# Two selective scans in a fused model block: the last group of four states taken in halves, with zero products placed before the third group's sums

## The edit

In both Mamba blocks, for the last group only: VectorE scans states 0 and 1, multiplies them by C, scans states 2 and 3, and multiplies these by C one at a time. Before, it scanned all four at once and multiplied them in two pieces. TensorE's sum of the last two states is split into one wait and one product for each. After the sums of the second group, TensorE now also runs 6 zero products (128x128 by 128x512, bf16) into bank 0, which is free once its values are copied, before it waits for the third group's products.

```diff
--- before.py
+++ after.py
@@ -198,7 +198,8 @@
                      **{k: SPLITS[0] for k in ("high", "second", "third", "high_ps", "second_ps")}, "c_ps": 2,
                      "b_ps": SPLITS[0], "parts_ps": 1,
                      **{k: len(POOL_GROUPS) for k in ("b_copied", "pool_driven")}, "driven": NCH - len(POOL_GROUPS),
-                     **{k: NCH for k in ("b_ready", "c_ready", "decays", "scanned")}, "summed": 2 * NCH, "read": NCH + 1}
+                     **{k: NCH for k in ("b_ready", "c_ready", "decays")}, "scanned": NCH + 1, "summed": 2 * NCH + 1,
+                     "read": NCH + 2}
         MB = sems("mb", MB_COUNTS)
 
         def nth(s, name, n):
@@ -439,10 +440,10 @@
                 ins = spread(pe, s, which, PER * g + j, two_banks(at)[:, j, :])
             ins.then_inc(MB[("b_ready", "c_ready")[which]], 1)
 
-        def sum_states(pe, s, g, half):
-
-            pe.wait_ge(MB["read"], nth(s, "read", g + 1 + (half if g == NCH - 1 else 0)))
-            for j in range(PER // 2 * half, PER // 2 * (half + 1)):
+        def sum_states(pe, s, g, states, reads):
+
+            pe.wait_ge(MB["read"], nth(s, "read", reads))
+            for j in states:
                 ins = pe.matmul(bank(MAMBA_BANK["y"]), W["ident"], read[g][:, j, :], start=False, stop=(g == NCH - 1 and j == PER - 1))
             ins.then_inc(MB["summed"], 1)
 
@@ -484,14 +485,20 @@
             spread_group(pe, s, 1, 1, C_BANK[1])
             pe.wait_ge(m["b_copied"], nth(s, "b_copied", 1))
             spread_group(pe, s, 0, 3, B_BANK[3])
-            sum_states(pe, s, 0, 0)
+            sum_states(pe, s, 0, (0, 1), 1)
             spread_group(pe, s, 1, 2, C_BANK[2])
-            sum_states(pe, s, 0, 1)
+            sum_states(pe, s, 0, (2, 3), 1)
             pe.wait_ge(m["read"], nth(s, "read", 2))
             spread_group(pe, s, 1, 3, C_BANK[3])
-            for g in range(1, NCH):
-                for half in range(2):
-                    sum_states(pe, s, g, half)
+            sum_states(pe, s, 1, (0, 1), 2)
+            sum_states(pe, s, 1, (2, 3), 2)
+            pe.wait_ge(m["b_copied"], nth(s, "b_copied", 2))
+            keep_warm(pe, B_BANK[3], 6)
+            sum_states(pe, s, 2, (0, 1), 3)
+            sum_states(pe, s, 2, (2, 3), 3)
+            sum_states(pe, s, 3, (0, 1), 4)
+            sum_states(pe, s, 3, (2,), 5)
+            sum_states(pe, s, 3, (3,), 6)
 
         def combine_pe(pe):
 
@@ -942,6 +949,15 @@
             dve.wait_ge(m["dt"], nth(s, "dt", 1))
             dve.scalar_tensor_tensor(dtu[:], minus_dt[:], -1.0, u[:], ALU.mult, ALU.mult).then_inc(m["dtu"], 1)
 
+        def scan_dve(dve, g, states):
+            flat = state[g][:, states, :].rearrange("p j t -> p (j t)")
+            dve.tensor_tensor_scan(flat, decay[g][:, states, :].rearrange("p j t -> p (j t)"), flat, 0.0, ALU.mult,
+                                   ALU.add).then_inc(MB["scanned"], 1)
+
+        def read_dve(dve, g, states):
+            dve.tensor_tensor(read[g][:, states, :], state[g][:, states, :], two_banks(C_BANK[g])[:, states, :],
+                              ALU.mult).then_inc(MB["read"], 1)
+
         def mamba_scan_dve(dve, s):
             m = MB
             driven = 0
@@ -956,17 +972,22 @@
                     driven += 1
                     dve.wait_ge(m["driven"], nth(s, "driven", driven))
                 dve.wait_ge(m["decays"], nth(s, "decays", g + 1))
-                flat = state[g].rearrange("p j t -> p (j t)")
-                dve.tensor_tensor_scan(flat, decay[g][:].rearrange("p j t -> p (j t)"), flat, 0.0, ALU.mult,
-                                       ALU.add).then_inc(m["scanned"], 1)
-                dve.wait_ge(m["scanned"], nth(s, "scanned", g + 1))
-                dve.wait_ge(m["c_ready"], nth(s, "c_ready", g + 1))
-                parts = 2 if g == NCH - 1 else 1
-                for j in range(parts):
-                    states = slice(PER // parts * j, PER // parts * (j + 1))
-                    dve.tensor_tensor(read[g][:, states, :], state[g][:, states, :], two_banks(C_BANK[g])[:, states, :],
-                                      ALU.mult).then_inc(m["read"], 1)
-            dve.wait_ge(m["summed"], nth(s, "summed", 2 * NCH))
+                if g < NCH - 1:
+                    scan_dve(dve, g, slice(0, PER))
+                    dve.wait_ge(m["scanned"], nth(s, "scanned", g + 1))
+                    dve.wait_ge(m["c_ready"], nth(s, "c_ready", g + 1))
+                    read_dve(dve, g, slice(0, PER))
+
+            last = NCH - 1
+            scan_dve(dve, last, slice(0, 2))
+            dve.wait_ge(m["scanned"], nth(s, "scanned", NCH))
+            dve.wait_ge(m["c_ready"], nth(s, "c_ready", NCH))
+            read_dve(dve, last, slice(0, 2))
+            scan_dve(dve, last, slice(2, 4))
+            dve.wait_ge(m["scanned"], nth(s, "scanned", NCH + 1))
+            read_dve(dve, last, slice(2, 3))
+            read_dve(dve, last, slice(3, 4))
+            dve.wait_ge(m["summed"], nth(s, "summed", 2 * NCH + 1))
             dve.tensor_tensor(y2[:], bank(MAMBA_BANK["y"]), sz[:], ALU.mult).then_inc(m["y2"], 1)
 
         def negate_dve(dve, r, k, count):
```

## The computation

```python
a = exp(dt[..., None] * A)                 # decay, per row and state
bx = dt[..., None] * B[:, None, :] * u[..., None]
def step(h, inp):
    h = a_t * h + b_t
    y = einsum('bdn,bn->bd', h, c_t)       # sum over the 16 states
    return (h, y)
y = ys + u * D
y = y * silu(z)
return y @ W_outp.T
```

## The kernel as it stood

| | before |
|---|---|
| median of 3 runs | 155.21 us (154.91 to 156.06) |
| span of the profiled execution, slowest core (core 3) | 153.7 us |
| spans of the other cores in it | 150.9 to 153.1 us |
| mean granted TensorE clock, core 3 | 0.857 |
| TensorE matmul busy | 120.1 us (78%) |
| VectorE busy | 105.5 us (69%) |
| ScalarE busy | 77.3 us (50%) |
| GpSimd busy | 38.4 us (25%) |
| the scans (8 of them), VectorE | 21.1 us |
| the sums over states (64 instructions, two for each state), TensorE | 18.8 us |

### One profiled run, no edit

The page is one execution under the profiler, slowest core; times in us unless marked ns, Lnnn a source line. Parts: engine busy times, 40 slices in busy tenths (PEclk is TensorE's granted clock), DMA queues, the critical chain, the costliest instruction groups (busy, mean ns, idle before and its releaser), DMA issues.

```text
span 153.7 us, 1706 instructions; the slowest of 8 cores (150.9 to 153.7 us)
## 1 busy us (share of the span) xinstructions
PE 120.1 (78%) x504; PEld 67.4 (44%) x504; DVE 105.5 (69%) x289; ACT 77.3 (50%) x177; POOL 38.4 (25%) x60
## 2 busy tenths in 40 slices
PE   6879597964989779967994698999987687867820
PEld 2235143853733258812231286355543353644510
DVE  1433098999719417999779998599315499999252
ACT  3078339750029425999999922234320689540000
POOL 1140400689999240000056000000001003430010
PEclk9999779999599999995577555599999959997796
DMA  2998000000000000000000000000000000000000
GB/s 82 239 313 190 5 0 4 0 0 2 0 2 0 0 2 4 0 0 0 0 0 0 0 2 0 0 2 2 4 0 0 0 0 0 4 0 0 0 0 17
DMA packets 762, 3.37 MB, mean 22 GB/s; under 512 B 112, under 2 KB 176, under 8 KB 624
## 3 DMA queue, kind: packets, MB, share of 16 engines
q1 hardware_dynamic: 752, 3.25, 8.1%
HBM read 3.19 MB, written 0.07 MB: 21 GB/s over the span
## 4 chain that ended last, share of the span: by engine, by line
PE 33%; DVE 26%; issue 15%; ACT 9%; DMA 8%; POOL 3%; DVEq 2%; SPq 1%; POOLq 0%; ACTq 0%
DMA table_late<-in_late 8%; DVE state_all L960 7%; PE psum L602 5%; PE psum L547 5%; PE psum L446 4%; DVE top L1004 3%; DVE read_all L1039 3%; PE psum L375 3%; PE psum L557 3%; PE psum L538 3%; PE psum L593 3%; ACT decay L741 2%; PE psum L533 2%; ACT above L790 2%; DVE state_all L954 2%
## 5 line engine op out<-in xcount | busy, mean ns | idle before, releaser
L375 PE MATMUL psum<-zeros 128*128 128x512 bf16 x92 | 28.1, 446 | 3.4 <-POOL sel L313 2.2
L446 PE MATMUL psum<-read_all,table_mid 128*128 128x256 f32 x64 | 18.8, 444 | 4.2 <-DVE read_all L967 4.2
L960 DVE TENSOR_TENSOR_SCAN state_all<-decay,state_all 128x1024 f32<-128x1024 f32 x8 | 21.1, 2634 | 0.8 <-ACT decay L741 0.6
L790 ACT ACTIVATE above<-attn,neg_top 128x256 bf16<-128x256 f32 x42 | 18.5, 508 | 0.0
L557 PE MATMUL psum<-above,push 128*128 128x256 bf16 x42 | 13.0, 348 | 5.7 <-ACT above L790 4.9
L446 PEld LDWEIGHTS psum<-read_all,table_mid 128*128 128x128 f32 x64 | 13.4, 222 | 7.9 <-DVE read_all L967 6.0
L1004 DVE MAX8 top<-psum 128x8 f32<-128x256 f32 x42 | 15.2, 418 | 1.8 <-PE psum L557 1.8
L280 POOL TENSOR_TENSOR state_all<-dtu,b_copy 128x1024 f32<-128x1024 f32 x4 | 10.2, 2544 | 25.0 <-ACT b_copy L746 25.0
L375 PEld LDWEIGHTS psum<-zeros 128*128 128x128 bf16 x92 | 9.1, 109 | 15.9 <-issue 6.8
L274 POOL TENSOR_TENSOR gn_rs<-gn_var,neg_half 64x1 f32<-64x1 f32 x4 | 2.2, 552 | 53.6 <-DVE gn_var L893 53.6
L741 ACT ACTIVATE decay<-minus_dt,rate 128x255 f32<-128x255 f32 x32 | 13.5, 496 | 0.5 <-DVE minus_dt L941 0.5
(11 more groups left out here) (240 smaller groups left out, 208.9 us busy)
## 6 DMA issues: line engine op xcount, KB each, us to landing
table_late<-in_late SPq DMA_DIRECT2D x1, 1216.0 KB, 12.7
table_mid<-in_mid SPq DMA_DIRECT2D x1, 749.5 KB, 7.8
table_early<-in_early SPq DMA_DIRECT2D x1, 457.0 KB, 5.5
rows<-in_rows SPq DMA_DIRECT2D x1, 352.0 KB, 13.0
rows<-in_rows SPq DMA_DIRECT2D x1, 208.0 KB, 12.7
table_first<-in_first SPq DMA_DIRECT2D x1, 128.5 KB, 2.8
out<-out_sb SPq DMA_DIRECT2D x1, 64.0 KB, 2.0
```

The lines of the kernel that those rows point to most:

```text
L375: pe.matmul(bank(k, P, 512), zeros[:, 0:P], zeros[:], start=True, stop=True)
L446: ins = pe.matmul(bank(MAMBA_BANK["y"]), W["ident"], read[g][:, j, :], start=False, stop=(g == NCH - 1 and j == PER - 1))
L790: act.activation(above[:, n % RING, :], attn[:, t, :], ACT.Relu, bias=neg_top[:, 1 + r, t:t + 1]).then_inc(AT["above"], 1)
L960: dve.tensor_tensor_scan(flat, decay[g][:].rearrange("p j t -> p (j t)"), flat, 0.0, ALU.mult, ALU.add).then_inc(m["scanned"], 1)
```

## Measured

Run time went up by 2.4%.

The kernel became slower: 159.19 us (158.46 to 160.09, 4 runs) against 155.51 us for the kernel before in the same comparison, a ratio of 1.0237 with a 95% interval of 1.0175 to 1.03. The forecast was 153.6, so the sign was wrong.

A forecast was written before the change was run, and what follows sets the result against it. Bound at each scan's end: VectorE's last scan, its products with C, then TensorE's sums. Savings of 0.6 per scan at full clock, else about 1.4 and 1.2, sum to 1.2 to 2.6 us; 1.6 taken: 153.6 us, range 152.7 to 155.0.

The forecast's parts named there:

- Half a scan costs VectorE 1.17 us, twice, and its work ends only 0.15 us later than before: End of each scan, VectorE: 1.17 us, 0.65 for a half product, 1.17, 0.35 twice; ends about 3.75 after start.
- TensorE sums the first half early and has little left at the end: Last group's sums: first half starts earlier; one state's sum remains, ending about 0.55 us after its product, near 4.35.
- The strongest way to the other side: Clock falls anyway or during zeros (2.6 us), delaying third group: 0.6 to 1.2 us lost per scan, about 156.6; slower 0.05.
- The change saves 0.6 us a scan at full clock, and 1.2 to 1.4 where the clock was low: End of each scan: about 1.4 us saved in the second, 1.2 in the first; only 0.6 each at full clock.
- 1.6 us is taken from between 1.2 and 2.6: Total saving over both scans: 1.2 to 2.6 us, taken as 1.6 because the slowest core counts and clocks vary.

## Afterwards

### Why the prediction was wrong

The prediction took only the two scans into its sum, and the loss came from what stands around them. Point by point (the ratios are against the kernel before, run beside each variant):

- **Half a scan costs VectorE 1.17 us, twice, and its work ends only 0.15 us later than before.** This was near in the second block (1.22 each, work 0.26 us later) and wrong in the first, where the second half scan took 2.45 us on all eight cores. Cutting one VectorE instruction in two lets GpSimd, which had been held for the whole scan, come through at the cut: its 1.39 us product for the next layer's weights (wpair) now starts just ahead of the second half, which waits for it. With GpSimd's product held until the scan was done, the half scan took 1.22 us, and the first block, from its product dt*u to its product by silu(z) (y2), 20.25 us instead of 21.49 (20.60 before). The profile before showed the danger: a GpSimd product of one element a row took 2.13 us beside the scan of 2.28. The Trainium skill, page "SBUF — State Buffer", section "Who interferes with whom", says that a VectorE instruction with two SBUF inputs contends with a GpSimd instruction that reads SBUF, that the port pair they share is an exclusive lock, that the order of issue decides who waits, and that a VectorE instruction with at most one SBUF input, outside certain modes, does not contend. The traces agree on both orders: 2.13 us for the small GpSimd product behind the scan, 2.45 for the half scan behind the large one. They agree too that the product with C, which has one input in PSUM, isn't hit: two of them took 0.75 us with wpair beside them, and 0.75 in the second block, where GpSimd had nothing to do.

- **TensorE sums the first half early and has little left at the end.** It did, and by that it stood idle: its last sums had to wait 1.69 us for the slow half scan, and right behind them the layer's tail (from y2 to the next layer's statistics) runs as a chain of small products. On four of eight profiled cores the granted clock fell from 1.00 to 0.50 there, and the tail took 10.27 to 11.69 us instead of 7.82. This is the main cause of the measured outcome. It was shown by filling that idle time with six zero products and leaving all else: no profiled tail was long any more, and the ratio went from 1.0237 to 1.0032 (about 3.2 of the 3.7 us lost), although the half scan still took 2.45 us. What was left fits the later end of the first block, 0.9 us over most cores of the kernel before, less the 0.35 that the second block gains. With the idle time shortened to 0.46 us instead, by holding GpSimd, the kernel took 154.58 us (0.9924).

- **The strongest way to the other side: the clock falls anyway, or while the zeros run, and 0.6 to 1.2 us a scan are lost.** The clock was named, but for the wrong place. The step that failed is that a fall was priced only inside the sums; the stretch behind y2, where the same fall costs 2.5 to 3.9 us because the products there are waited for one after the other, was left out of the sum. The added zero products were not needed for that loss: without the split they gave 0.9962, and the split without them 1.0226. The Trainium skill, page "TensorE: Matmul & The Clock Gate", section "What's actually happening", puts it as "the default state is throttled, and activity releases the throttle". The trace of the slowest core agrees in that the fall comes behind a thin stretch: TensorE was busy for 0.00, 0.31, 0.82 and 0.57 of four successive microseconds, then the clock was at 0.50 from 44 us on. Four other cores kept 1.00 through the same stretch.

- **The change saves 0.6 us a scan at full clock, and 1.2 to 1.4 where the clock was low.** The mechanism was right and the size too large. At full clock the second block fell from 19.55 to 19.21 us, and the first, with GpSimd held, from 20.60 to 20.25: about 0.35 each. The last sum ended 4.71 us after the scan's start, where 4.35 had been worked out: VectorE was done at 3.86 and not 3.75, and the last state's sum was in 0.85 us behind its product and not 0.55. On cores with the low clock the second block went from between 20.04 and 20.34 to between 19.92 and 20.05. On the slowest core the end of the scan did win 1.12 us (4.71 for 5.83), but the clock now fell ahead of the sums, GpSimd's product for the last group came 0.83 us later, and the scan before the last took 4.11 us instead of 3.26.

- **The slowest core counts and clocks vary between cores, so 1.6 us is taken from between 1.2 and 2.6.** A value from the middle of the cores was the wrong use of that. The highest of eight counts, and something that comes to a part of the cores comes to nearly every execution: with the change 11 of 32 core spans were above 155.2 us, at least one in each of the four executions, against 2 of 344 before. (Not each of the 11 is a fall in the tail: one of five in the profiled execution was a core with a late start.) That is why the median moved by 3.7 us while three of eight cores in the profiled execution stood where they had been.

### What to carry to other kernels

Before cutting a long VectorE instruction in two, look at what GpSimd holds back behind it: the next GpSimd instruction can slip in at the cut, and it may be longer than what the cut wins. When an engine's work is moved earlier, price the idle time left before the next piece by what stands behind it. A kernel whose time is the highest of many cores should be judged by the share of cores that meet the bad case, so read all cores' stages, not only the slowest core's.

### What the runs showed of the hardware that was not expected

- A fall of TensorE's clock came after 1.69 us of idle time plus sparse work on four of eight cores and not on the other four, though their timelines to that point were alike to 0.02 us (the first block's scan work took 21.48 or 21.49 us on all eight). The program alone does not settle it, and what does stays open.
- Once fallen, the clock stayed at 0.50 from 44 to 52 us on the slowest core, although TensorE shows as busy for all of it.
- The third scan of the second block ended 2.15 us after the GpSimd product running beside its start, in both kernels: it took 3.26 us where that product had 1.11 us left, and 4.11 where it had 1.96 left.
- Six zero products in one stage went with a 1.35 us longer attention stage, tens of microseconds later, on 21 of 32 cores, against 5 of 32 without them. On the slowest core this is 1.43 of the 4.6 us between the two profiles. It is no loss by itself in the metric (the kernel before with these zero products alone came to 0.9962), and why it comes was not found.
